# The last adjacency row sum moves to ScalarE, the third norm is cut into three groups, and one mask moves to GpSimd

## The chip, the cores and the metric

The kernel runs on the eight cores of one Trainium2 chip, one graph of the batch per core, with no exchange between cores. The time is the device time of the slowest core in microseconds. Each core has TensorE (PE, matmuls into PSUM), VectorE (DVE), ScalarE (ACT), GpSimd (POOL) and SyncE (SP, here only an issuer of transfers). They run on their own instruction queues and meet at semaphores.

## The reference

The input is x, 1024 nodes by 128 features, and a weighted adjacency matrix, 1024 by 1024, for each graph. Four graph layers follow one another. Each is `x = x + layer(relu(layernorm(x)), adj)`:

- layer 0: aggregate with adj, add (1 + eps) h, a two-layer perceptron 128 to 256 to 128
- layer 1: `deg = sum(adj + I)`, `d = deg ** -0.5`, aggregate with `d adj d`, a linear map, relu
- layer 2: eight-head attention; the edge weight adj times a head weight is added to the scores, and entries with adj = 0 are masked out
- layer 3: four graph-attention heads, mixed with a softmax over the adjacency row itself, then elu and a mean over heads

The part that matters here:

```python
deg = jnp.sum(adj_hat, axis=-1)                       # layer 1: one row sum per node
d_inv_sqrt = jnp.where(deg > 0, deg ** (-0.5), 0.0)
h = jnp.maximum(_layernorm(x, axis=-1), 0.0)          # ahead of each layer
scores = jnp.where(adj_mask[:, None], scores, -jnp.inf)   # layer 2: the mask
coefs_adj = jax.nn.softmax(adj_seq, axis=-1)          # layer 3: row maxima, exp row sums
```

## The kernel before

Nodes are laid on 128 partitions in T = 8 tiles. `adjN[:, t, :]` holds row tile t of adj (128 rows by 1024), `adjT` the transposed matrix, `x` and `hN` the features and the normalised features by tile. Work is written out by hand, engine by engine, and each engine runs its list strictly in order; a semaphore wait holds everything behind it on that engine.

The norms. `LN_GROUPS[i]` cuts the eight tiles of norm i (0 to 3) into groups. For each group VectorE runs `statistics` (L1134 to L1143: one bn_stats and one bn_aggr per tile, then variance + eps, which releases GpSimd), GpSimd runs `norm` (L448 to L451: the power -0.5), VectorE runs `coefficients` (L1145 to L1150), and ScalarE runs `normalise` (L523) on tiles up to 5. Tiles 6 and 7 are always done by VectorE in `last_tiles` (L1152 to L1157), behind the last group's coefficients. Norm 2, the third, has two groups of four tiles and is written by `layer_norm` (L1159 to L1168); its `meanwhile` is VectorE's mask 4 (L1282).

The degrees of layer 1. `sum_row` on VectorE (L1198) and `row_sum` on ScalarE (L546) give the row sums: VectorE those of tiles 0, 1, 2 and 7, ScalarE those of 3 to 6. `degrees(g)` (L1207 to L1214) waits for ScalarE's sums by `plain_sum` and prepares a group, GpSimd's `degree_power(g)` (L453 to L456) takes the power, `inverse_degrees(g)` (L1216 to L1219) multiplies, and `coefficients(1, g, with_degree=True)` multiplies once more (L1149) before it releases ScalarE (L1150). `max_row` (L1202) takes the row maxima for layer 3: that of row 0 stands between `degrees(2)` and `inverse_degrees(2)` (L1254), the other seven behind the norm (L1261).

GpSimd's list in this stretch (L485 to L499): the powers, masks 0 to 3 (`mask`, L458: 0 where adj has an entry, -1e30 where not, as bf16), the two powers of norm 2, then seven zero fills (L499) that wait for `k_part` and the masks. VectorE makes masks 4 to 7 (L1263 to L1269): 4 in norm 2, 5 and 6 at L1285 and L1286, 7 at L1344. Mask t is written into the first half of row t - 1 of `adjN`, so mask t must stand behind mask t - 1, which reads that row, and behind ScalarE's exponential sum of it (`adj_sum`). TensorE adds the mask of tile t >= 2 to the scores of each head (L918); `wait_mask` (L344) is the wait for it.

SP waits for each zero fill, then issues the transfer of that head's key rows (L407). VectorE's L1284, L1295 and L1297 take the two halves of the first projection k out of PSUM; L1320 takes the row maxima of tiles 0 and 1 of each head, L1312 folds the others.

Of the kernel before, what the change touches and what calls it, by code (L numbers as in the profile page):

```python
# [24 lines left out]
def graph_layers(nc, x_in, adj_rows, adj_cols, small_in, early_in, late_in, turned_in, out, scratch, shifts, rho_row, sizes):  # L25
# [11 lines left out]
    HT = T // 2  # L37

    LN_ACT = T - 2
    THIRDS, HALVES = [(0, 2), (2, 4), (4, 8)], [(0, 4), (4, 8)]  # L40
    LN_GROUPS = [THIRDS, THIRDS, HALVES, THIRDS]
    ACT_ROWS = (3, 4, 5, 6)
    POOL_MASKS = 4
    WARM = (11, 2, 14, 8, 4, 9, 3)
    assert D == P and NH == 2 and H == 8 and T == 8 and H3 == 4

# [82 lines left out]
    with ExitStack() as ctx:  # L129
# [214 lines left out]
        def wait_mask(eng, t):  # L344
            if t < POOL_MASKS:
                eng.wait_ge(pool_mask, t + 1)
            else:
                eng.wait_ge(mask_ready, t - POOL_MASKS + 1)

        def wait_normalised(eng, i, t):  # L350

# [85 lines left out]
        @block.gpsimd  # L437
        def _(pool):
            nc.gpsimd.memset(ident[:, :], 0.0).then_inc(setup_pool, 1)
            nc.gpsimd.memset(one, 1.0).then_inc(setup_pool, 1)  # L440
            nc.gpsimd.memset(mhalf, -0.5).then_inc(setup_pool, 1)
            nc.gpsimd.memset(minus_one, -1.0).then_inc(setup_pool, 1)
            pool.wait_ge(setup_pool, 4)
            nc.gpsimd.affine_select(out=ident[:, :], in_=ident[:, :], compare_op=ALU.not_equal, fill=1.0,  # L444
                                    base=0, pattern=[[-1, P]], channel_multiplier=1).then_inc(setup_pool, 1)
            pool.wait_ge(setup_pool, 5)

            def norm(i, g):  # L448
                c = slice(*LN_GROUPS[i][g])
                pool.wait_ge(ln_var, group_number(i, g))  # L450
                nc.gpsimd.tensor_tensor(rstd[:, c], ve[:, c], mhalf[:, c], ALU.pow).then_inc(ln_rstd, 1)  # L451

            def degree_power(g):  # L453
                c = slice(*THIRDS[g])
                pool.wait_ge(deg_ok, g + 1)
                nc.gpsimd.tensor_tensor(dpos[:, c], degc[:, c], mhalf[:, c], ALU.pow).then_inc(deg_power, 1)  # L456

            def mask(t):  # L458
                pool.wait_ge(rows_in[t], 16)
                if t:  # L460
                    pool.wait_ge(adj_sum, t)
                    pool.wait_ge(pool_mask, t)
                nc.gpsimd.tensor_scalar(maskN[t], adjN[:, t, :], 0.0, MASKED, ALU.is_equal, ALU.mult).then_inc(pool_mask, 1)

            def penalised_bias(j):
                pool.wait_ge(cols_in[j], 16)
                if j:
                    pool.wait_ge(pm_ready, j)
                apart(pool)
                nc.gpsimd.tensor_scalar(m0[:, :], adjT[:, j, :], 0.0, MASKED, ALU.is_equal, ALU.mult).then_inc(m0_ready, 1)  # L470
                pool.wait_ge(m0_ready, j + 1)
                if j >= 2:
                    pool.wait_ge(pm_used, j - 1)
                s = (j % 2) * 2 * N
                nc.gpsimd.tensor_tensor(pm[:, s:s + N], m0[:, :], adjT[:, j, :], ALU.add)  # L475
                nc.gpsimd.tensor_tensor(pm[:, s + N:s + 2 * N], m0[:, :], adjT[:, j, :], ALU.subtract).then_inc(pm_ready, 1)  # L476

            for g in range(3):
                norm(0, g)
            wait_normalised(pool, 0, LN_ACT - 1)  # L480
            wait_normalised(pool, 0, T - 1)
            pool.wait_ge(small_loaded, 16)
            nc.gpsimd.tensor_tensor(xin[:, :, :], xin[:, :, :], b2r.unsqueeze(1).to_broadcast([P, T, P]), ALU.add).then_inc(x_based, 1)
            penalised_bias(0)
            degree_power(0)  # L485
            norm(1, 0)
            norm(1, 1)
            degree_power(1)
            norm(1, 2)
            degree_power(2)  # L490
            for t in range(POOL_MASKS):
                mask(t)
            for g in range(2):
                norm(2, g)
            pool.wait_ge(k_part, 1)
            for h in range(1, H):
                wait_mask(pool, h)
                pool.wait_ge(adj_sum, h + 1)
                nc.gpsimd.memset(adjN[:, h, HALF:N], 0.0).then_inc(k_zero, 1)  # L499
            pool.wait_ge(mneg_ready, 2)  # L500
            for j in range(1, T):
                penalised_bias(j)


            wait_read(pool, "amax")
            pool.wait_ge(pm_ready, T)
            for j in range(T):
                nc.gpsimd.tensor_tensor(adjT[:, j, :], adjT[:, j, :], amT[:, :], ALU.subtract).then_inc(d_ready, 1)  # L508
            for g in range(3):
                norm(3, g)  # L510


            pool.wait_ge(b3_ready, 1)
            wait_normalised(pool, 3, LN_ACT - 1)
            wait_normalised(pool, 3, T - 1)
            pool.wait_ge(pm_used, T)
            for t in range(T):
                nc.gpsimd.tensor_tensor(hb[:, t, :].rearrange("p (h d) -> p h d", h=H3), b3r,
                                        hN[:, t, :].unsqueeze(1).to_broadcast([P, H3, P]), ALU.add).then_inc(hb_ready, 1)

        @block.scalar
        def _(act):
            def normalise(k, g, src):  # L523
                act.wait_ge(ln_coef, group_number(k, g))
                for t in range(LN_GROUPS[k][g][0], min(LN_GROUPS[k][g][1], LN_ACT)):
                    nc.scalar.activation(hN[:, t, :], src[:, t, :], ACT.Relu, bias=nm[:, t:t + 1],  # L526
                                         scale=rstd[:, t:t + 1]).then_inc(h_ready, 1)
# [18 lines left out]
            def row_sum(t):  # L546
                act.wait_ge(rows_in[t], 16)
                nc.scalar.activation(dump, adjN[:, t, :], ACT.Copy, accum_out=asum[:, t:t + 1]).then_inc(plain_sum, 1)
                act.wait_ge(plain_sum, ACT_ROWS.index(t) + 1)

# [38 lines left out]
            row_sum(5)  # L589
            normalise(1, 1, x)  # L590
            row_sum(6)
            normalise(1, 2, x)
            for t in range(5):
                exp_sum(t)
# [525 lines left out]
        def _(dve):  # L1120
# [13 lines left out]
            def statistics(i, g, src):  # L1134
                a, b = LN_GROUPS[i][g]
                for t in range(a, b):
                    last = V.bn_stats(st[:, t, :], src[:, t, :])
                own(last)
                apart(dve)
                for t in range(a, b):  # L1140
                    last = V.bn_aggr(mv[:, t, :], st[:, t, :])
                own(last)
                V.tensor_scalar(ve[:, a:b], mv[:, a:b, 1], LN_EPS, None, ALU.add).then_inc(ln_var, 1)  # L1143

            def coefficients(i, g, with_degree=False):  # L1145
                c = slice(*LN_GROUPS[i][g])
                dve.wait_ge(ln_rstd, group_number(i, g))
                if with_degree:
                    own(V.tensor_tensor(rstd[:, c], rstd[:, c], dinv[:, c], ALU.mult))  # L1149
                V.scalar_tensor_tensor(nm[:, c], mv[:, c, 0], -1.0, rstd[:, c], ALU.mult, ALU.mult).then_inc(ln_coef, 1)  # L1150
# [8 lines left out]
            def layer_norm(i, src, ready, meanwhile=None):  # L1159
                ready(0)  # L1160
                statistics(i, 0, src)
                ready(1)
                coefficients(i, 0)
                statistics(i, 1, src)
                if meanwhile:
                    meanwhile()
                coefficients(i, 1)
                last_tiles(i, src)  # L1168

            def half_nodes(u):  # L1170
# [36 lines left out]
            def degrees(g):  # L1207

                c = slice(*THIRDS[g])
                if g:  # L1210
                    dve.wait_ge(plain_sum, (0, 1, 4)[g])
                own(V.tensor_scalar(deg[:, c], asum[:, c], 1.0, None, ALU.add))
                V.tensor_scalar(degc[:, c], deg[:, c], 1e-30, None, ALU.max).then_inc(deg_ok, 1)
                own(V.tensor_scalar(deg[:, c], deg[:, c], 0.0, None, ALU.is_gt))  # L1214
# [34 lines left out]
            inverse_degrees(1)  # L1249
            coefficients(1, 1, with_degree=True)  # L1250
            statistics(1, 2, x)
            sum_row(7)
            degrees(2)
            max_row(0)  # L1254
            inverse_degrees(2)
            coefficients(1, 2, with_degree=True)
            last_tiles(1, x)
# [5 lines left out]
            def mask(t):  # L1263
                dve.wait_ge(adj_sum, t)
                if t == POOL_MASKS:
                    dve.wait_ge(pool_mask, t)
                else:
                    dve.wait_ge(mask_ready, t - POOL_MASKS)
                V.tensor_scalar(maskN[t], adjN[:, t, :], 0.0, MASKED, ALU.is_equal, ALU.mult).then_inc(mask_ready, 1)  # L1269
# [13 lines left out]
            dve.wait_ge(k_half, 1)  # L1283
            own(V.tensor_copy(parts[:, 1, 0, 0:HALF], U[uses[("k", 0)][0]][:, 0:HALF]))  # L1284
            mask(5)  # L1285
            mask(6)  # L1286

            def k_bits(k):
                u = wait_full(dve, "k", k)
# [297 lines left out]
```

## Time and profile before

The median of three runs is 307.55 us (307.31 to 307.65). The profiled execution took 307.45 us, of which its slowest core spans 305.7 us from first to last instruction (the eight cores: 303.2 to 305.7 us).

| | busy us | share of the span | instructions |
|---|---|---|---|
| TensorE, matmuls | 282.2 | 92% | 1604 |
| TensorE, weight loads | 158.4 | 52% | 1604 |
| VectorE | 254.7 | 83% | 427 |
| ScalarE | 225.8 | 74% | 277 |
| GpSimd | 128.9 | 42% | 75 |

The stretches of the span, in the order of the layers: 0 to 36 us loading and layer 0, 36 to 50 us the aggregation of layer 1 beside the row maxima, 50 to 64 us the linear map, the third norm and the first projections, 64 to 117 us the maxima of the scores, 125 to 200 us the scores and their exponentials, then layer 3. The busy shares are averages over these, and say little about a single place; the chain of waits and the timelines do. In a timeline row the first number is the start in us from the span's start, the second the duration; a row with x2 merges neighbours of one line, and its duration is that of both.

### The profile page before, as it was taken

How to read it: one execution, taken by the hardware profiler on the slowest of the kernel's cores; microseconds unless marked ns; L12 is line 12 of the kernel's file. 1: busy time of each engine (PE TensorE's matmuls, PEld its weight loads, DVE VectorE, ACT ScalarE, POOL GpSimd, SP SyncE). 2: the span in 40 equal slices, each digit the busy share in tenths (PEclk: the TensorE clock that was granted, in tenths of full speed). 3: DMA queues.
4: the chain of work that ended last, by engine and by line, in shares of the span. 5: the costliest groups of instructions: out<-in, count | busy, mean ns of one | idle time of the engine just before them, and what ended most of it. 6: DMA issues, size and time to landing. Idle time of an engine off the chain costs nothing.

```text
span 305.7 us, 4410 instructions; the slowest of 8 cores (303.2 to 305.7 us)
## 1 busy us (share of the span) xinstructions
PE 282.2 (92%) x1604; PEld 158.4 (52%) x1604; DVE 254.7 (83%) x427; ACT 225.8 (74%) x277; POOL 128.9 (42%) x75
## 2 busy tenths in 40 slices
PE   7999999889999899788998999999998999999992
PEld 7456548534444346511111111157643879999992
DVE  2727899886999999999999999976344979999975
ACT  1766668667997896588888888977687766979612
POOL 1592499330000000799998889993940000000000
PEclk9999999999999999999999999999999999999998
DMA  6999600015799300000000000000004600000001
GB/s 161 342 302 340 225 0 3 0 25 211 112 131 132 41 3 0 3 3 0 0 2 1 0 0 2 1 0 2 0 2 101 175 0 2 1 2 2 0 2 70
DMA packets 7098, 18.34 MB, mean 60 GB/s; under 512 B 914, under 2 KB 1458, under 8 KB 7074
## 3 DMA queue, kind: packets, MB, share of 16 engines
q1 hardware_dynamic: 7076, 18.06, 24.0%
q8 instruction: 13, 0.21, 0.3%
q14 instruction: 9, 0.07, 0.1%
HBM read 15.70 MB, written 2.13 MB: 58 GB/s over the span
## 4 chain that ended last, share of the span: by engine, by line
PE 40%; DVE 40%; issue 10%; DMA 5%; ACT 2%; POOL 1%; SPq 1%; DVEq 0%; POOLq 0%; ACTq 0%
PE U L1091 18%; DVE ring L1369 10%; DVE ring L1312 7%; DVE U L1320 6%; DVE adjN L1369 5%; PE U L776 4%; PE U L1038 3%; DVE stat L1204 3%; DMA adjT<-adj_cols 3%; PE U L753 2%; PE U L1087 2%; DMA misc<-scratch_rho 2%; POOL stat L451 1%; PE U L913 1%; PE U L1044 1%
## 5 line engine op out<-in xcount | busy, mean ns | idle before, releaser
L1091 PEld LDWEIGHTS U<-stacks,ring 128*128 128x128 f32 x512 | 57.6, 192 | 1.4 <-issue 1.2
L1091 PE MATMUL U<-stacks,ring 128*128 128x129 f32 x512 | 57.7, 275 | 0.0
L470 POOL TENSOR_SCALAR m<-adjT 128x1024 f32<-128x1024 f32 x8 | 29.1, 3635 | 54.4 <-DVE mneg L1330 53.2
L531 ACT ACTIVATE ring<-U 128x1024 bf16<-128x1024 f32 x48 | 45.5, 1027 | 7.5 <-PE U L918 3.6
L1369 DVE SCALAR_TENSOR_TENSOR ring<-pm,col,U 128x1024 f32<-128x1024 f32 x40 | 48.3, 1274 | 0.1
L640 ACT ACTIVATE ring<-ring 128x1024 f32<-128x1024 f32 x40 | 42.3, 1057 | 6.2 <-DVE ring L1369 1.5
L753 PE MATMUL U<-stacks 97*128 97x512 bf16 x120 | 36.3, 384 | 8.3 <-DVE ring L1369 5.2
L913 PE MATMUL U<-adjN,misc 128*128 128x512 bf16 x128 | 35.5, 379 | 2.6 <-DVEq L1293 1.5
L1312 DVE TENSOR_TENSOR ring<-ring 128x1536 bf16<-128x1536 bf16 (+2 forms) x40 | 29.6, 755 | 1.9 <-ACT ring L531 1.3
L776 PE MATMUL U<-adjT,hN 128*128 128x512 f32 x64 | 30.0, 598 | 1.0 <-ACT hN L526 0.7
L753 PEld LDWEIGHTS U<-stacks 97*128 97x128 bf16 x120 | 6.8, 97 | 45.3 <-DVE ring L1369 29.2
L918 PE MATMUL U<-adjN,identB 128*128 128x512 bf16 x96 | 28.6, 379 | 0.0
L1369 DVE SCALAR_TENSOR_TENSOR adjN<-pm,col,U 128x1024 f32<-128x1024 f32 x20 | 24.3, 1273 | 0.0
L931 PE MATMUL U<-ring,va 128*32 128x512 f32 x176 | 23.4, 605 | 0.2 <-ACT ring L645 0.2
L640 ACT ACTIVATE adjN<-adjN 128x1024 f32<-128x1024 f32 x20 | 21.1, 1057 | 2.7 <-DVE adjN L1369 0.3
L913 PEld LDWEIGHTS U<-adjN,misc 128*128 128x128 bf16 x128 | 11.7, 98 | 19.6 <-DVE mx L1320 3.2
L799 PE MATMUL U<-ident 128*128 128x128 f32 x142 | 19.9, 295 | 1.6 <-POOL ident L444 1.6
L1504 DVE SCALAR_TENSOR_TENSOR ring<-stacks,td,adjT 128x1024 f32<-128x1024 f32 x16 | 19.8, 1276 | 1.4 <-ACT stacks L704 1.4
L475 POOL TENSOR_TENSOR pm<-m,adjT 128x1024 f32<-128x1024 f32 x8 | 19.0, 2378 | 3.9 <-DVEq L1359 3.5
L799 PEld LDWEIGHTS U<-ident 128*128 128x128 f32 x142 | 19.1, 211 | 2.2 <-POOL ident L444 1.6
L476 POOL TENSOR_TENSOR pm<-m,adjT 128x1024 f32<-128x1024 f32 x8 | 19.1, 2381 | 0.0
L508 POOL TENSOR_TENSOR adjT<-adjT,caT 128x1024 f32<-128x1024 f32 x8 | 18.7, 2387 | 0.1
(189 smaller groups left out, 458.1 us busy)
## 6 DMA issues: line engine op xcount, KB each, us to landing
adjT<-adj_cols SPq DMA_DIRECT2D x8, 512.0 KB, 10.7
adjN<-adj_rows SPq DMA_DIRECT2D x8, 512.0 KB, 17.8
stacks<-scratch_qk_parts SPq DMA_DIRECT2D x12, 256.0 KB, 13.7
scratch_qk_parts<-misc SPq DMA_DIRECT2D x2, 768.0 KB, 4.8
misc<-scratch_rho SPq DMA_DIRECT2D x3, 512.0 KB, 7.1
late_sb<-late SPq DMA_DIRECT2D x1, 900.0 KB, 19.9
xin<-x_tiles SPq DMA_DIRECT2D x2, 256.0 KB, 5.7
tmpT<-scratch_rho SPq DMA_DIRECT2D x1, 512.0 KB, 10.0
```

Source lines behind the costliest of these rows:

```text
L470: nc.gpsimd.tensor_scalar(m0[:, :], adjT[:, j, :], 0.0, MASKED, ALU.is_equal, ALU.mult).then_inc(m0_ready, 1)
L531: freed(nc.scalar.activation(dst, u[:, :], ACT.Copy), *key)
L640: nc.scalar.activation(score_tile(n), score_tile(n), ACT.Exp).then_inc(weights, 1)
L753: last = pe.matmul(half(u, i), lhsT, half(rhs, i), start=True, stop=True)
L776: last = pe.matmul(half(u, k), hN[:, m, :], half(adjT[:, m, :], k), start=(m == 0), stop=(m == T - 1 and k == 0), skip_group_check=True)
L799: pe.matmul(out, ident[:, :], ident[:, :], start=True, stop=True)
L913: last = pe.matmul(half(u, i), parts[:, 0, 0, t * P:(t + 1) * P], half(kh[h], i), start=True, stop=t < DIRECT)
L918: last = pe.matmul(half(u, i), identB[:, :], half(maskN[t], i), start=False, stop=True)
L931: last = pe.matmul(pv[32 * h4:32 * h4 + 32, k * HALF:(k + 1) * HALF], va[:, j, HG * g + h4, :], half(score_tile(b * HG + h4), k), start=(j ...
L1091: return pe.matmul(acc_of(h, t), ring[:, j, t * P:(t + 1) * P], vals[:, j, h, :], start=(j == 0 and t in (0, 3, 6)), stop=(j == T - 1), sk ...
L1312: ins = V.tensor_tensor(f[:, :, 0:width], f[:, :, 0:width], f[:, :, width:2 * width], ALU.max)
L1369: ins = V.scalar_tensor_tensor(score_tile(n), pm[:, bass.ds(sign[h] + (j % 2) * 2 * N, N)], wabs[:, h:h + 1], u[:, :], ALU.mult, ALU.add)
```

## The change

The row sum of tile 7 is taken off VectorE (`sum_row(7)`) and put on ScalarE behind the row sum of tile 6; `degrees(2)` then waits for five of ScalarE's sums, not four. On VectorE the maximum of row 0 now stands ahead of `degrees(2)`. The third norm is cut into groups of four, two and two tiles: `layer_norm` has a third `statistics`, ahead of the coefficients of the second group, and mask 4 stands between the coefficients of the second and the third group; GpSimd has three powers for this norm. Mask 6 moves from VectorE to GpSimd, behind these three powers and ahead of the zero fills, with a wait for VectorE's masks 4 and 5 and for the exponential sums of rows 0 to 5. The waits on masks follow: mask 7 on VectorE waits for GpSimd's fifth mask.

```diff
     LN_ACT = T - 2
-    THIRDS, HALVES = [(0, 2), (2, 4), (4, 8)], [(0, 4), (4, 8)]
-    LN_GROUPS = [THIRDS, THIRDS, HALVES, THIRDS]
-    ACT_ROWS = (3, 4, 5, 6)
-    POOL_MASKS = 4
+    THIRDS = [(0, 2), (2, 4), (4, 8)]
+    LN_GROUPS = [THIRDS, THIRDS, [(0, 4), (4, 6), (6, 8)], THIRDS]
+    ACT_ROWS = (3, 4, 5, 6, 7)
+    POOL_MASKS, LATE_MASK = 4, 6
...
             if t < POOL_MASKS:
                 eng.wait_ge(pool_mask, t + 1)
             else:
-                eng.wait_ge(mask_ready, t - POOL_MASKS + 1)
+                eng.wait_ge(*((pool_mask, POOL_MASKS + 1) if t == LATE_MASK else (mask_ready, (4, 5, 7).index(t) + 1)))
...
             for t in range(POOL_MASKS):
                 mask(t)
-            for g in range(2):
+            for g in range(3):
                 norm(2, g)
+            pool.wait_ge(mask_ready, 2)
+            pool.wait_ge(adj_sum, LATE_MASK)
+            nc.gpsimd.tensor_scalar(maskN[LATE_MASK], adjN[:, LATE_MASK, :], 0.0, MASKED, ALU.is_equal, ALU.mult).then_inc(pool_mask, 1)
             pool.wait_ge(k_part, 1)
...
             row_sum(6)
+            row_sum(7)
             normalise(1, 2, x)
...
                 coefficients(i, 0)
                 statistics(i, 1, src)
+                statistics(i, 2, src)
+                coefficients(i, 1)
                 if meanwhile:
                     meanwhile()
-                coefficients(i, 1)
+                coefficients(i, 2)
                 last_tiles(i, src)
...
                 if g:
-                    dve.wait_ge(plain_sum, (0, 1, 4)[g])
+                    dve.wait_ge(plain_sum, (0, 1, 5)[g])
...
             statistics(1, 2, x)
-            sum_row(7)
+            max_row(0)
             degrees(2)
-            max_row(0)
             inverse_degrees(2)
...
                 if t == POOL_MASKS:
                     dve.wait_ge(pool_mask, t)
+                elif t == LATE_MASK + 1:
+                    dve.wait_ge(pool_mask, POOL_MASKS + 1)
                 else:
                     dve.wait_ge(mask_ready, t - POOL_MASKS)
...
             mask(5)
-            mask(6)
```

## Rows read from the trace of the kernel before

**Rows 1.** The chain that ended last, in order of time: start, us, what.

```profile
49.01 1.14 DVE stat L1204
...
59.85 0.55 PE U L791 x3
```

**Rows 2.** Windows: length, busy of PE, PEld, DVE, ACT, POOL, clock, DMA share, GB/s.

```profile
73.40:117.00 43.60, 42.09 (x193) 18.28 (x192) 42.84 (x68) 38.71 (x43) 0.00 (x0) 1.00 0.65 99
```

**Rows 3.** Timeline of VectorE, end of the second norm.

```profile
35.65 1.21 DVE L1200 TENSOR_REDUCE stat<-adjN 128x1 f32<-128x1024 f32 x1
...
37.10 0.17 DVE L1213 TENSOR_SCALAR stat<-stat 128x4 f32<-128x4 f32 x1
...
38.70 0.79 DVE L1219 TENSOR_TENSOR stat<-stat 128x4 f32<-128x4 f32 x1
39.53 0.16 DVE L1149 TENSOR_TENSOR stat<-stat 128x4 f32<-128x4 f32 x1
39.73 0.16 DVE L1150 SCALAR_TENSOR_TENSOR stat<-mv,stat 128x4 f32<-128x4 f32 x1
```

**Rows 4.** Timeline of ScalarE: row sums, exponential sums, tiles of the norms.

```profile
35.11 1.04 ACT L548 ACTIVATE ring<-adjN 128x1024 f32<-128x1024 f32 x1
36.05 0.19 ACT L548 ACTIVATION_READ_ACCUMULATOR ring<-adjN 128x1 f32 x1
39.98 0.88 ACT L526 ACTIVATE hN<-x,stat 128x128 f32<-128x128 f32 x2 [3.74 <-DVE stat L1150]
...
42.54 1.15 ACT L566 ACTIVATE ring<-adjN,stat 128x1024 f32<-128x1024 f32 x1 [0.54 <-DVE stat L1205]
...
43.85 1.15 ACT L566 ACTIVATE ring<-adjN,stat 128x1024 f32<-128x1024 f32 x1
...
58.92 0.88 ACT L526 ACTIVATE hN<-x,stat 128x128 f32<-128x128 f32 x2 [0.45 <-DVE stat L1150]
```

**Rows 5.** Timeline of GpSimd: the last degree power and mask 0.

```profile
37.35 1.01 POOL L456 TENSOR_TENSOR stat<-stat,col 128x4 f32<-128x4 f32 x1 [0.52 <-DVE stat L1213]
38.44 3.64 POOL L463 TENSOR_SCALAR mask<-adjN 128x1024 bf16<-128x1024 f32 x1
```

**Rows 6.** Timeline of VectorE in the first 17 us, small steps of the setup.

```profile
12.77 2.02 DVE L1189 TENSOR_SCALAR col<-small_sb 128x8 f32<-128x8 f32 x1
14.83 0.17 DVE L1190 TENSOR_TENSOR col<-small_sb,col 128x8 f32<-128x8 f32 x1
15.03 0.90 DVE L1191 TENSOR_SCALAR col<-col 128x8 f32<-128x8 f32 x1
```

**Rows 7.** Timeline of GpSimd over the same time.

```profile
12.42 2.35 POOL L483 TENSOR_TENSOR xin<-xin,small_sb 128x1024 f32<-128x1024 f32 x1 [1.29 <-ACT hN L526]
14.85 3.65 POOL L470 TENSOR_SCALAR m<-adjT 128x1024 f32<-128x1024 f32 x1
```

**Rows 8.** Timeline of GpSimd: powers of two and four columns, zero fills.

```profile
32.21 0.70 POOL L451 TENSOR_TENSOR stat<-stat,col 128x2 f32<-128x2 f32 x1 [1.53 <-DVE stat L1143]
...
57.30 1.39 POOL L451 TENSOR_TENSOR stat<-stat,col 128x4 f32<-128x4 f32 x1 [2.42 <-DVE stat L1143]
63.66 2.85 POOL L499 MEMSET adjN<- 128x512 f32 x6 [4.97 <-DVE misc L1291]
```

**Rows 9.** Timeline of VectorE: statistics of two and four tiles, third norm.

```profile
31.06 0.48 DVE L1137 BATCH_NORM_STATS2 st<-x 128x6 f32<-128x128 f32 x2
...
32.04 0.16 DVE L1212 TENSOR_SCALAR stat<-stat 128x2 f32<-128x2 f32 x1
...
55.63 0.86 DVE L1137 BATCH_NORM_STATS2 st<-x 128x6 f32<-128x128 f32 x4
...
57.13 0.69 DVE L1269 TENSOR_SCALAR adjN<-adjN 128x1024 bf16<-128x1024 f32 x1
58.73 0.16 DVE L1150 SCALAR_TENSOR_TENSOR stat<-mv,stat 128x4 f32<-128x4 f32 x1 [0.90 <-POOL stat L451]
...
62.26 0.75 DVE L1297 TENSOR_SCALAR adjN<-U,headm 128x512 bf16<-128x512 f32 x1
```

## Prediction

> **What bounds the kernel now.** I began with the chain of waits, because shares of busy time mix stages. From 36 to 50 us it lies on VectorE almost alone: a row sum, the small steps of the degrees, then eight row maxima, of which the last ends at 50.2 just ahead of the third norm [rows 1]. Later the chain lies on the second half of the projections for q and k, whose transposes start at 59.85. From 73.4 to 117 us VectorE is busy 42.84 of 43.60 us [rows 2], so what the front gains or loses arrives at the end one for one: nothing in between has slack to swallow it. The change touches only what lies ahead of 73 us. I therefore read the timelines of VectorE, ScalarE and GpSimd side by side over two places: the end of the second norm (35 to 41 us) and the third norm (55 to 63 us). The span is 305.7 us in the table of the profile, the run was 307.45, the median is 307.55; the sum is made against 307.45.
>
> **Part 1, row sum 7 to ScalarE.** VectorE loses one reduction: 35.65 to 36.86, 1.21 us [rows 3]. If that were the path, it would be a gain of 1.25 with the gap behind it. But the degrees of tiles 4 to 7 need this sum. ScalarE's row sum 6 starts at 35.11 and its accumulator has been read at 36.24 [rows 4], so 1.13 us for one. Two neighbouring sums of exponentials are 1.31 us from start to start (42.54, 43.85) with 1.15 us of work [rows 4]; a plain sum has 1.05, so 1.21, and row sum 7 runs from 36.32 to 36.32 + 1.13 = 37.45. VectorE has by then done the maximum of row 0, which is moved ahead (35.65 to 37.04), and stands idle. With 0.1 us of signalling (VectorE's L1150 ended at 39.89, ScalarE started at 39.98 [rows 3, 4]) the degrees start at 37.55, where they started at 36.90 (0.20 ahead of L1213) [rows 3]. L1213 then runs 37.75 to 37.94 and the power, which follows it by 0.06 and takes 1.01 (37.29, 37.35) [rows 3, 5], ends at 39.01. Before, row 0's maximum covered this power; now nothing does.
>
> **What meets VectorE behind the power.** GpSimd starts mask 0 at 38.44, 0.08 behind the power's end [rows 5]. VectorE's product with two operands in SBUF at 38.70 (L1219) took 0.79 us, where its sisters take 0.16 (L1149, L1150) [rows 3]. The same is seen once more, early: GpSimd's tensor_scalar of the same size starts at 14.85, VectorE's L1190 at 14.83 still takes 0.17, and the next, at 15.03, takes 0.90 [rows 6, 7]. The two stalled ones end at GpSimd's start + 1.05 and + 1.08, and what follows at 39.53, while the mask still runs, has its usual length (0.16 for L1149) [rows 3]. So I read: a 128x1024 tensor_scalar of GpSimd shuts out VectorE instructions with two SBUF inputs, and tensor_scalars within SBUF, for its first 0.9 us and not after. The Trainium skill (SBUF — State Buffer, Who interferes with whom) says that the two engines share a port pair under an exclusive lock, kept for the whole instruction. The first half agrees; L1189, 2.02 us long inside GpSimd's L483, agrees with both halves [rows 6, 7]; for the masks the measured 0.9 of 3.64 us decides against the second half.
>
> In the changed kernel mask 0 starts at 39.09. L1219 can start at 39.05 (a power of four columns releases VectorE 0.04 after its end: 57.30 + 1.39, then 58.73 [rows 8, 9]), so it slips in as L1190 did, to 39.21; L1149 then stands in the shut time and ends at 39.09 + 1.08 = 40.17; L1150 runs 40.21 to 40.37. Before, it ended at 39.89 [rows 3]. Part 1 costs **+0.48 us**. Bounds: if L1219 itself is caught it ends at 40.14 and L1150 at 40.54, +0.65; if nothing is caught L1150 ends at 39.61, -0.28. I take the caught L1149 since both rows that show the situation show a stall. Everything behind waits for this step: ScalarE's tiles 4 and 5, TensorE's aggregation from tile 4, VectorE's last tiles and the seven maxima. ScalarE's extra 1.21 us costs it nothing: it was idle 3.74 us ahead of 39.98 [rows 4].
>
> **Part 2, the third norm in three groups.** Statistics of four tiles take 55.63 to 57.13 = 1.50 from start to start; two tiles take 31.06 to 32.04 = 0.98 [rows 9]. Two groups of two take 1.96, +0.46 on VectorE, and one more coefficient step takes 0.08 (start to start). In times of before: group 1's variance is out at 56.7, its power (two columns, 0.70 [rows 8]) ends at 57.48, the coefficients run at 57.59 without a wait, mask 4 from 57.67 to 58.36 (0.69) [rows 9]. Group 2's variance is out at 57.68, so its power starts at 57.76, under mask 4. Before, the power under mask 4 took 1.39, not 1.01: it ended 0.87 behind the mask's end (57.82) [rows 8, 9]. Two columns need 0.31 less, so it ends 0.56 behind 58.36, at 58.92. With 0.1 of signalling the last coefficients run at 59.02, where they ran at 58.73: the last two tiles are **0.3 later**, although the middle two can be 0.45 earlier (ScalarE starts them at 58.92 now, released by the last coefficients, after 0.45 us of idling [rows 4]). TensorE now starts three transposes at 59.85, released by tiles 5 to 7 together, 0.55 us [rows 1]. After: tiles 4 and 5 are done early, tiles 6 and 7 are out at about 60.15, two transposes take 0.37, from 60.2 to 60.57, against 60.40. Part 2 costs **+0.17 us**. Bounds: if the power gets its columns in ahead of mask 4 (they are to start within 0.01 us of each other) the last coefficients come at about 58.5, and TensorE's transposes run without the wait that now stands ahead of 59.85, which is worth less than one transpose (0.55 / 3 = 0.18): -0.15; the upper end is another 0.1 of signalling, +0.3.
>
> **Part 3, mask 6 to GpSimd.** VectorE loses 0.69 us ahead of the first key product (a mask as at 57.13 [rows 9]). The next instruction but one, at 62.26, reads the second half of k, which TensorE delivers at 62.2, two products behind the transposes [rows 1, 9]. So the 0.69 becomes idle time: 0. On GpSimd mask 6 is queued behind the last power and waits for mask 5, at about 61.5; 3.63 us bring it to 65.2. Behind it stand the six zero fills, which started at 63.66 and took 2.85 us [rows 8]; they move to 65.2 to 68.1, the key rows' transfers on SP's queue with them, 1.5 us later. The seventh fill is held by mask 7 as before, and TensorE wants the first key rows only behind all of head 0, at about 73. It wants mask 6 in the seventh tile of head 0, at about 71. This costs nothing; if the cover were gone it would be at most that 1.5. A second meeting is possible: the key product behind mask 5 reads and writes SBUF alone and follows the mask directly, ahead of GpSimd's start by some 0.1 us; if mask 6 came first, that product would end at +1.05, about 62.6, and the chain would lose 0.2.
>
> **The sum.** +0.48 + 0.17 + 0 = +0.65 us, 307.45 to **308.1 us**; range of this case alone 307.8 to 308.4.
>
> **The rivals.** (A) *The shut time does not bite at the degrees*: for it speaks that the instructions are within 0.05 us of each other, against it both rows with a stall. -0.28 and between -0.15 and +0.17: 307.0 to 307.4, take 307.2. (B) *Caught at each meeting*: L1219 itself (+0.65), the upper end of part 2 (+0.3) and the key product (+0.2) give 308.6; this decides from the point where GpSimd's mask is first by a few hundredths. (C) *Faster*: VectorE's work is what counts, and ScalarE's sum is in time. Then 1.25 is gained at the row sum, less 0.5 of VectorE in part 2: 306.7. It would need ScalarE's sum 0.9 us earlier, or a maximum long enough to cover it; [rows 4] speak against it, and the degrees' power would still stand bare. (D) *The lock lasts a whole mask*: L1149 would be held until mask 0 ends at 39.09 + 3.63 = 42.7, 2.8 us later than before: 310.4. The 0.79 us of L1219 inside a 3.64 us mask speaks against it. By the Trainium skill's rule on the exclusive lock (SBUF — State Buffer, Who interferes with whom), carried to its end, this would be so. (E) The order is not changed as the text says, or the profile's shortest differences mean nothing: 307.5.
>
> **How the numbers follow.** Forecast 0.55, A 0.20, B 0.12, C 0.06, D 0.02, E 0.05. A measurement of this kernel can tell about 0.2%, 0.6 us, from no change; the border to slower is at 308.17, just above the forecast, so I split the forecast's case: 0.28 of it within and 0.27 over. Slower: 0.27 + 0.12 + 0.02 = 0.41. Faster: C and 0.03 of A, 0.09. Same: the rest, 0.50. The range leaves out C, D and a part of B: 307.0 to 308.7. Two cases of opposite sign hold most of it; the likeliest one's own range is 307.8 to 308.4.
>
> **What would show it.** In the changed profile: ScalarE's fifth row sum ends at about 37.45, and VectorE is idle ahead of L1212 and again ahead of L1219 (0.5 and 1.0 us); either L1149 or L1219 is 0.8 to 1.1 us long (rival A: both 0.16); VectorE's last coefficients of the second norm end 0.5 us later. In the third norm the last power is about 1.2 us long and VectorE waits about 0.7 us for it. The instruction behind the key product waits for TensorE. The stretch from 73 to 117 us keeps its length. I am wrong if VectorE comes to the third norm earlier than 50.28, or if a stage behind 73 us changes its length.

## The result and the profile after

The changed kernel took 308.33 us, the kernel before on the same chips 307.65 us (medians of 13 runs each). The ratio is 1.0022 with an interval of 1.0013 to 1.003: slower by 0.7 us. The prediction had said 308.1, +0.65; its border between no change and slower, 0.2%, lies at 308.27 on these chips, just under the result: barely on the slower side, to which the prediction had given 0.41, against 0.50 for no change. In some executions of any of these kernels the cores of one die take some per cent longer at a lower granted clock (326.03 us once among these 13); the ratios leave them out, the medians do not. The profiled run took 308.53 us, of which its slowest core, core 1, spans 306.8.

The page of the changed kernel:

```profile
span 306.8 us, 4415 instructions; the slowest of 8 cores (303.7 to 306.8 us)
...
PE 283.9 (93%) x1604; PEld 160.7 (52%) x1604; DVE 253.7 (83%) x427; ACT 227.1 (74%) x279; POOL 132.9 (43%) x77
```

VectorE gave up 1 us of work (254.7 to 253.7), ScalarE took 1.3 and GpSimd 4.0, as the change says, and the kernel still became slower. The chain of waits shows where: what was a 1.21 us reduction followed by short steps on VectorE is now a path through three engines.

```profile
36.25 1.16 ACT ring L551 x2
...
37.89 1.02 POOL stat L456
38.99 1.04 DVE stat L1225
...
58.31 1.15 POOL stat L451
```

The timeline of VectorE at these places (lines of the code have moved by 4 to 7: L1149 is now L1153, L1150 is L1154, L1219 is L1225, L1213 is L1219):

```profile
37.43 0.17 DVE L1218 TENSOR_SCALAR stat<-stat 128x4 f32<-128x4 f32 x1 [0.42 <-ACT ring L551]
...
38.99 1.03 DVE L1225 TENSOR_TENSOR stat<-stat 128x4 f32<-128x4 f32 x1 [1.12 <-POOL stat L456]
40.06 0.16 DVE L1153 TENSOR_TENSOR stat<-stat 128x4 f32<-128x4 f32 x1
40.26 0.16 DVE L1154 SCALAR_TENSOR_TENSOR stat<-mv,stat 128x4 f32<-128x4 f32 x1
...
58.21 0.69 DVE L1276 TENSOR_SCALAR adjN<-adjN 128x1024 bf16<-128x1024 f32 x1
59.48 0.16 DVE L1154 SCALAR_TENSOR_TENSOR stat<-mv,stat 128x2 f32<-128x2 f32 x1 [0.58 <-POOL stat L451]
...
61.24 0.69 DVE L1276 TENSOR_SCALAR adjN<-adjN 128x1024 bf16<-128x1024 f32 x1
61.85 0.35 DVE L1301 TENSOR_SCALAR adjN<-misc,headm 128x512 bf16<-128x512 bf16 x1
62.95 0.75 DVE L1303 TENSOR_SCALAR adjN<-U,headm 128x512 bf16<-128x512 f32 x1 [0.75 <-PE U L891]
```

Against [rows 3] there are two new pieces of idle time, 0.42 and 1.12 us, and the product of `inverse_degrees` takes 1.03 us where it took 0.79. Its coefficients end at 40.42, 39.89 before. The mask removed ahead of the key product has left 0.75 us of waiting for TensorE.

GpSimd (mask 0 is L463, mask 6 L497, the zero fills L502) and ScalarE (its row sums L551):

```profile
37.89 1.01 POOL L456 TENSOR_TENSOR stat<-stat,col 128x4 f32<-128x4 f32 x1 [1.10 <-DVE stat L1219]
38.98 3.64 POOL L463 TENSOR_SCALAR mask<-adjN 128x1024 bf16<-128x1024 f32 x1
...
57.33 0.70 POOL L451 TENSOR_TENSOR stat<-stat,col 128x2 f32<-128x2 f32 x1 [1.91 <-DVE stat L1147]
58.31 1.14 POOL L451 TENSOR_TENSOR stat<-stat,col 128x2 f32<-128x2 f32 x1 [0.28 <-DVE stat L1147]
62.03 3.67 POOL L497 TENSOR_SCALAR adjN<-adjN 128x1024 bf16<-128x1024 f32 x1 [2.58 <-DVE adjN L1276]
```

```profile
36.25 1.06 ACT L551 ACTIVATE ring<-adjN 128x1024 f32<-128x1024 f32 x1
37.21 0.19 ACT L551 ACTIVATION_READ_ACCUMULATOR ring<-adjN 128x1 f32 x1
40.52 0.88 ACT L529 ACTIVATE hN<-x,stat 128x128 f32<-128x128 f32 x2 [3.12 <-DVE stat L1154]
```

Mask 0 starts at 38.98, the product at 38.99: it is the product itself that meets the mask, and it ends at the mask's start + 1.04. The last power of the third norm starts under mask 4 (58.21 to 58.90) and takes 1.14 us; two columns without a mask take 0.70. TensorE transposes tiles 0 to 3 at 56.99, and the last four come two at a time:

```profile
56.99 1.40 PE L795 MATMUL U<-ident,hN 128*128 128x128 f32 x4 [0.70 <-ACT hN L529]
...
60.04 0.38 PE L795 MATMUL U<-ident,hN 128*128 128x128 f32 x2
60.67 0.44 PE L795 MATMUL U<-ident,hN 128*128 128x128 f32 x2 [0.25 <-DVE hN L1161]
```

The windows of core 1, columns as in [rows 2]:

```profile
73.40:117.00 43.60, 42.09 (x194) 18.26 (x192) 42.17 (x68) 38.73 (x43) 0.00 (x0) 1.00 0.68 105
125.00:130.00 5.00, 4.37 (x20) 3.48 (x21) 4.15 (x4) 3.99 (x4) 4.92 (x2) 0.70 0.01 3
```

The first is the stretch where nothing should change. The second is particular to this core in this run: the granted clock is 0.70 there, a mixture of the full level (2.4 GHz, 1.00) and the half one (1.2 GHz), and from the first to the ninth of the mixed scores of layer 2 (L1375, the scores with the weighted adjacency added), around that spell, this core needs 1.4 us longer than the other seven. That spell is not the change's: the same kernel run again (e10, below) has it on no core, while single cores of other kernels here have it too, at 0.79 from 123 to 131 us (two each of e5 and e6, one each of e4, e7 and e9).

### A measure of the front that does not depend on the slowest core

The slowest core's span depends on which core meets such a spell, and its start on the loads. To price parts of 0.2 us I read one distance on VectorE on every core: from the start of the statistics of four tiles in the second norm (L1137, L1141 after: 34.11 on core 1) to the start of the first maximum of the scores (L1320, L1326 after: 64.64). After: 30.53. It is the same on all eight cores within 0.03 us of the figure given, 0.04 in e2, unless a text below says otherwise. The kernel before has 29.79. **The change costs 0.74 us in the front.** The next head's maximum follows 9.43 us later in both.

### The profile page after: what moved, and what is told of

It is laid out like the page before. It is cut to its first block, busy times and chain, and to the rows that moved or that the text cites. A ratio compares the mean times of both kernels' runs of the same rounds, so it can differ in the third digit from the quotient of the medians.

```text
span 306.8 us, 4415 instructions; the slowest of 8 cores (303.7 to 306.8 us)
## 1 busy us (share of the span) xinstructions
PE 283.9 (93%) x1604; PEld 160.7 (52%) x1604; DVE 253.7 (83%) x427; ACT 227.1 (74%) x279; POOL 132.9 (43%) x77
## 4 chain that ended last, share of the span: by engine, by line
PE 45%; DVE 39%; issue 9%; ACT 2%; DMA 2%; POOL 2%; DVEq 0%; POOLq 0%; ACTq 0%
PE U L1095 18%; DVE ring L1375 8%; DVE ring L1318 7%; DVE U L1326 6%; DVE adjN L1375 5%; PE U L780 4%; PE U L803 4%; PE U L757 3%; PE U L1042 3%; DVE stat L1210 3%; PE U L1091 2%; DMA misc<-scratch_rho 1%; POOL stat L451 1%; PE U L935 1%; PE U L917 1%
## 5 line engine op out<-in xcount | busy, mean ns | idle before, releaser
L1375 DVE SCALAR_TENSOR_TENSOR ring<-pm,col,U 128x1024 f32<-128x1024 f32 x40 | 48.4, 1278 | 1.2 <-PE U L757 1.0
L757 PE MATMUL U<-stacks 97*128 97x512 bf16 x120 | 37.0, 391 | 8.2 <-DVE ring L1375 5.0
L1375 DVE SCALAR_TENSOR_TENSOR adjN<-pm,col,U 128x1024 f32<-128x1024 f32 x20 | 24.3, 1278 | 0.0
L803 PE MATMUL U<-ident 128*128 128x128 f32 x142 | 21.8, 314 | 1.6 <-POOL ident L444 1.6
L803 PEld LDWEIGHTS U<-ident 128*128 128x128 f32 x142 | 21.3, 230 | 2.5 <-POOL ident L444 1.6
L451 POOL TENSOR_TENSOR stat<-stat,col 128x2 f32<-128x2 f32 (+1 forms) x12 | 10.2, 852 | 21.2 <-DVE stat L1147 21.2
```

The source lines that it names most:

```text
L757: last = pe.matmul(half(u, i), lhsT, half(rhs, i), start=True, stop=True)
L803: pe.matmul(out, ident[:, :], ident[:, :], start=True, stop=True)
L1375: ins = V.scalar_tensor_tensor(score_tile(n), pm[:, bass.ds(sign[h] + (j % 2) * 2 * N, N)], wabs[:, h:h + 1], u[:, :], ALU.mult, ALU.add)
```

## The experiments

### Each part alone, and the whole again

The sum part is put into the kernel before by itself (twice, e1 and e9), then the groups, then the mask; and the changed kernel is run again (e10) on the same chip as e9.

```diff
 # e1, e9: the sum alone
-    ACT_ROWS = (3, 4, 5, 6)
+    ACT_ROWS = (3, 4, 5, 6, 7)
...
-            sum_row(7)
+            max_row(0)
             degrees(2)
-            max_row(0)
             inverse_degrees(2)
 # e2: the groups alone
-    LN_GROUPS = [THIRDS, THIRDS, HALVES, THIRDS]
+    LN_GROUPS = [THIRDS, THIRDS, [(0, 4), (4, 6), (6, 8)], THIRDS]
 # e3: the mask alone
+            pool.wait_ge(mask_ready, 2)
+            pool.wait_ge(adj_sum, LATE_MASK)
+            nc.gpsimd.tensor_scalar(maskN[LATE_MASK], ...)
...
             mask(5)
-            mask(6)
```

> Part 1 alone on the kernel before: row sum 7 on ScalarE, maximum of row 0 ahead of the degrees. Measure: the distance on VectorE from the last statistics of the second norm (34.15 us before) to the first score maximum (63.94), 29.79 us before and 30.53 in the changed kernel. My theory: the late sum and the meeting with mask 0 cost 0.55 to 0.6 of the 0.74, so 30.35 here, and the time is about 0.55 us (0.18%) over the kernel before; the product of the degrees (L1225 in the changed kernel) is 1.03 us long again. Rival, that the time lost comes from the third norm: 29.8 here and no change of time.

> Part 2 alone: the third norm in groups of four, two and two, mask 4 between the second and third coefficients. My theory: +0.17 us of distance (29.96), the last power about 1.14 us long because mask 4 of VectorE is under way, VectorE idle 0.6 us for it; time within 0.1% of before. Rival, that three groups bring the middle tiles earlier and so gain: 29.4 to 29.6.

> Part 3 alone: mask 6 on GpSimd behind the powers. My theory: 0.69 us less work on VectorE turns into idle time ahead of the second key product, which waits for TensorE; distance 29.79, and the time is the same within 0.1%. Rival, that VectorE is the bound there: -0.69 us. Rival on the other side, that the zero fills, 1.5 us later behind the mask, hold up the key rows of the first heads: the stretch from the first score maximum to the second head's first gets longer than its 9.43 us.

> Part 1 alone once more, since the first run of it left too few undisturbed times. Theory: distance 30.36 again, and 0.57 us (0.19%) over the kernel before. Rival: the lengthened front is given back later, and the time is that of before.

> The changed kernel on the same chip as the other two, to set it beside them. Theory: distance 30.53, time 0.74 us (0.24%) over the kernel before, and 0.17 over part 1 alone. The mean over the eight cores, which a single core's spell of low clock moves less than the slowest core, is to be longer by the same 0.7 us; if it is longer by 0.3 or less, part of the front's loss is given back later.

| kernel | distance, us | against before | time, ratio to before (interval) |
|---|---|---|---|
| before | 29.79 | | |
| sum alone (e1, e9) | 30.36, 30.36 | +0.57 | e9: 1.0017 (1.0005 to 1.003) |
| groups alone (e2) | 29.96 | +0.17 | 0.9993 (0.9981 to 1.0006) |
| mask alone (e3) | 29.80 | +0.01 | 0.9993 (0.9977 to 1.001) |
| changed again (e10) | 30.51 | +0.72 | 1.0032 (1.0018 to 1.0045) |

The parts add up: 0.57 + 0.17 + 0.01 = 0.75 against 0.74 for the whole (0.72 in e10). e1 has no ratio and says nothing of time. Only the sum's cost is larger than what a time can resolve, and its time agrees in sign: e9 took 308.23 us, the kernel before 307.57. The sum alone (e9) shows the same rows as the whole change:

```profile
37.46 0.17 DVE L1213 TENSOR_SCALAR stat<-stat 128x4 f32<-128x4 f32 x1 [0.41 <-ACT ring L548]
...
39.02 1.03 DVE L1220 TENSOR_TENSOR stat<-stat 128x4 f32<-128x4 f32 x1 [1.12 <-POOL stat L456]
```

and the groups alone the same long power and the same wait behind it. GpSimd, then VectorE, of e2:

```profile
58.51 1.14 POOL L451 TENSOR_TENSOR stat<-stat,col 128x2 f32<-128x2 f32 x1 [0.28 <-DVE stat L1143]
```

```profile
59.68 0.16 DVE L1150 SCALAR_TENSOR_TENSOR stat<-mv,stat 128x2 f32<-128x2 f32 x1 [0.59 <-POOL stat L451]
```

In e3 VectorE waits 0.81 us for TensorE where mask 6 was, and the distance does not move: the mask stood in the shadow of the projection.

### Mask 0 out of the way of the degrees

Is the length of the product caused by mask 0, and how much of the cost is that? Mask 0 needs nothing of the norm. In e4 (changed kernel) and e5 (kernel before) it stands ahead of GpSimd's first degree power.

```diff
             penalised_bias(0)
+            mask(0)
             degree_power(0)
...
-            for t in range(POOL_MASKS):
+            for t in range(1, POOL_MASKS):
                 mask(t)
```

> The changed kernel, with GpSimd's mask 0 moved ahead of its first degree power (about 23 us, where GpSimd is idle for 3.3 us), so that nothing of GpSimd runs beside the products of the degrees. My theory, that 0.87 us of the 1.03 us product is the meeting with mask 0: the product takes 0.16, distance 30.53 - 0.87 = 29.66, and the time falls by 0.8 to 0.9 us against the changed kernel, to 0.1 or 0.2 below the kernel before. Rival, that the late sum alone is the loss (the product is long for another reason, its wait for the power): the product keeps 1.03 and the distance 30.53.

> The kernel before with one move: GpSimd's mask 0 stands ahead of its first degree power, at about 23 us. My theory: the product of the degrees (L1219, 0.79 us) met mask 0 already in the kernel before, so it falls to 0.16 and the distance from 29.79 to 29.16 us; the time falls by 0.63 us (0.2%). Together with the 29.65 us of the changed kernel with the same move this prices the late sum without any meeting: 29.65 - 0.17 (three groups) - 29.16 = 0.32. Rival, that the powers of the third norm are then held up by masks 1 to 3 on GpSimd: part of the gain is lost ahead of the first group's coefficients.

VectorE and GpSimd of e4:

```profile
39.41 0.16 DVE L1226 TENSOR_TENSOR stat<-stat 128x4 f32<-128x4 f32 x1 [1.12 <-POOL stat L456]
```

```profile
24.20 3.63 POOL L463 TENSOR_SCALAR mask<-adjN 128x1024 bf16<-128x1024 f32 x1
...
38.30 1.01 POOL L456 TENSOR_TENSOR stat<-stat,col 128x4 f32<-128x4 f32 x1 [1.08 <-DVE stat L1220]
```

VectorE of e5:

```profile
38.82 0.15 DVE L1220 TENSOR_TENSOR stat<-stat 128x4 f32<-128x4 f32 x1
```

In both the product is back at its usual 0.15 to 0.16. The distances are 29.65 (e4) and 29.16 (e5). The early mask holds GpSimd's first degree power back by about a microsecond (27.58 in e5, 26.60 before), but that power still ends ahead of the step that needs it. So the meeting with mask 0 costs 30.53 - 29.65 = 0.88 us in the changed kernel and 29.79 - 29.16 = 0.63 us in the kernel before, which paid for it all along. Without any meeting the changed kernel is still 0.49 behind: 0.17 for the groups, and 0.32 for the late sum and the power that no maximum covers. The cost of the sum splits: **0.32 us of waiting and 0.25 us of a longer meeting.** The meeting is longer because the product starts 0.01 behind the mask, where before it started 0.26 behind it (38.70 against 38.44) and sat through that much less of the hold. In time, e5 took 307.35 us against 308.01 (0.9983, 0.9962 to 1.0004), and e4 was at 0.9988 (0.9973 to 1.0002): two times on the faster side that alone would decide nothing. The mean over the cores' spans in e5 is 304.55, in the kernel before on that chip 305.18: -0.63, the same as the distance.

### How long is the mask's grip? The mask in two halves

In e8 mask 0 of the changed kernel is made in two instructions of 512 columns.

```diff
+                if t == 0:
+                    nc.gpsimd.tensor_scalar(maskN[t][:, 0:HALF], adjN[:, t, 0:HALF], ...)
+                    nc.gpsimd.tensor_scalar(maskN[t][:, HALF:N], adjN[:, t, HALF:N], ...).then_inc(pool_mask, 1)
```

> The changed kernel with mask 0 as two instructions of 512 columns each. It asks how long the meeting lasts. If VectorE is shut out while GpSimd reads its whole input, the 1.03 us product falls to about 0.6 (0.43 us for 512 columns less). If it were a fixed time from the start of an instruction, the product keeps 1.03; if the lock lasted a whole instruction, it would be about 2 us here and would have been over 3.6 in the changed kernel.

GpSimd and VectorE of e8, core 1:

```profile
38.80 1.94 POOL L464 TENSOR_SCALAR mask<-adjN 128x512 bf16<-128x512 f32 x1
40.80 1.92 POOL L465 TENSOR_SCALAR mask<-adjN 128x512 bf16<-128x512 f32 x1
```

```profile
38.82 0.61 DVE L1229 TENSOR_TENSOR stat<-stat 128x4 f32<-128x4 f32 x1 [1.12 <-POOL stat L456]
...
39.86 0.96 DVE L1163 TENSOR_SCALAR hN<-x,stat 128x128 f32<-128x128 f32 x2
40.85 0.70 DVE L1165 TENSOR_SCALAR hN<-hN 128x256 f32<-128x256 f32 x1
```

The shut time goes with the columns: the product takes 0.61 instead of 1.03. But there are two masks now, and the second one takes its share: L1165 starts 0.05 behind it and takes 0.70 instead of 0.29, and L1163, which runs over the end of the first half, takes 0.96 instead of 0.60 (its second piece starts at 40.12 and is held to 40.82). That is -0.42 + 0.41 + 0.36 = +0.35. The distance is 30.86 on six cores, 0.33 more than with the mask in one piece, though the product itself is 0.42 shorter. On cores 1 and 3 it is 31.9 to 32.0; more on this in the last section. e8 ran once, in 309.61 us, which is no measure of its time.

### The mask held behind the coefficients

In e11 the kernel before keeps its place for mask 0, but GpSimd first waits for the last coefficients of the second norm.

```diff
             degree_power(2)
+            pool.wait_ge(ln_coef, 6)
             for t in range(POOL_MASKS):
```

> The kernel before, with mask 0 of GpSimd held until VectorE's last coefficients of the second norm. It removes the meeting in the other way, by a wait. The product L1219 falls to 0.16 as with the early mask, but the four masks, 3.81 us each from start to start, now start at 39.3 and end at 54.4, where the third norm's first variance is out at 53.1; so the power comes at 54.5, its coefficients at 55.5 and not 54.9. Theory: the whole 0.63 us is lost again to this new wait, distance 29.8 against 29.16 with the early mask, time as before. Rival: the stall alone counts, 29.16.

VectorE and GpSimd of e11, core 5:

```profile
38.67 0.15 DVE L1220 TENSOR_TENSOR stat<-stat 128x4 f32<-128x4 f32 x1
...
39.26 1.42 DVE L1156 TENSOR_SCALAR hN<-x,stat 128x128 f32<-128x128 f32 x2
...
53.80 0.60 DVE L1144 TENSOR_SCALAR stat<-mv 128x4 f32<-128x4 f32 x1
```

```profile
39.31 3.64 POOL L463 TENSOR_SCALAR mask<-adjN 128x1024 bf16<-128x1024 f32 x1 [0.98 <-DVE stat L1151]
...
50.75 3.63 POOL L463 TENSOR_SCALAR adjN<-adjN 128x1024 bf16<-128x1024 f32 x1 [0.18 <-POOL adjN L463]
```

The product is free (0.15), and the meeting has only moved: it now catches the next tensor_scalars in SBUF, VectorE's last tiles, which take 1.42 us instead of 0.60: the first piece starts 0.05 ahead of the mask and is caught all the same (1.17). I had expected 29.8 for this kernel, and because the powers behind the masks would come late. It is 30.03 on four cores, and the powers were not what set it: -0.63 for the product, +0.82 for the last tiles and +0.05 on a two-input step at 51.58 (0.75 instead of 0.69), in the first 0.9 us of mask 3, make +0.24. On the other four it is 31.2 to 31.4 (last section). The time is 308.71 us, 1.0038 (1.0025 to 1.0051). The row at 53.80 is a third case: it starts 0.58 ahead of the end of mask 3 (54.38) and takes 0.60 instead of 0.17. So a mask holds these steps in a first part and once more near its end. The late hold need not delay the queue: the row at 53.80 has its follower at 53.88 as usual, where in e8 the follower of L1163 had to wait.

Not every VectorE step is held, and the kernel before shows it. Mask 1 starts at 42.27, and a tensor_scalar of one column that starts 0.02 behind it has its usual 0.15 us. GpSimd, then VectorE:

```profile
42.27 3.63 POOL L463 TENSOR_SCALAR adjN<-adjN 128x1024 bf16<-128x1024 f32 x1 [0.18 <-POOL mask L463]
```

```profile
42.29 0.15 DVE L1205 TENSOR_SCALAR stat<-stat 128x1 f32<-128x1 f32 x1
```

The same step in the first 0.8 us of a GpSimd mask is never longer in any of the profiles, and the row maxima beside it (tensor_reduce) keep their 1.21. The prediction's reading, every tensor_scalar within SBUF, is too wide; the narrowest one seen held has four columns (L1144 above).

### Mask 4 behind the norm, and a kernel made of the findings

e6 is the changed kernel with mask 4 behind the whole third norm instead of in front of its last coefficients. e7 is built from all that was read: the row sum stays on VectorE, mask 0 goes early, the third norm has its three groups with mask 4 behind them, mask 6 is GpSimd's.

```diff
-            layer_norm(2, x, ready=add_lin1, meanwhile=lambda: mask(POOL_MASKS))
+            layer_norm(2, x, ready=add_lin1)
+            mask(POOL_MASKS)
```

> The changed kernel, with VectorE's mask 4 behind the last tiles of the third norm and no longer between the second and third coefficients. My theory, that the last power (1.14 us) is held by mask 4: it takes 0.70, the last tiles come 0.4 to 0.5 us earlier, TensorE's four transposes run without a gap, and the distance falls from 30.53 by about 0.3 us to 30.2. Rival, that TensorE is bound by the tiles of ScalarE: 30.5.

> What the theory makes of the parts: the kernel before with three groups, mask 6 on GpSimd, mask 0 early and mask 4 behind the last tiles; row sum 7 stays on VectorE. Theory: distance 29.16 - 0.17 = about 29.0 us, 0.8 us below before and 1.5 below the changed kernel, time about 0.25% below before. Rival, that mask 5 and the casts, now later on VectorE, hold up the second key product, so that the distance stays at 29.16 or above.

GpSimd's last power in e6, and then VectorE's coefficients behind the same power in e7:

```profile
58.00 0.70 POOL L451 TENSOR_TENSOR stat<-stat,col 128x2 f32<-128x2 f32 x1 [0.29 <-DVE stat L1147]
```

```profile
58.68 0.16 DVE L1154 SCALAR_TENSOR_TENSOR stat<-mv,stat 128x2 f32<-128x2 f32 x1 [0.74 <-POOL stat L451]
```

Without the mask the power takes 0.70 instead of 1.14. The distance of e6 is 30.08, 0.45 shorter than after (I expected 30.2), and of e7 28.87, 0.92 shorter than before (29.0 expected): 0.63 from mask 0, and 0.29 from the groups with mask 4 behind them (+0.17 - 0.45 = -0.28 from e2 and e6). e6's time is 307.99, 0.9997 (0.9979 to 1.0014). **e7 takes 307.15 us against 308.01, 0.9975 (0.9957 to 0.9993)**, and so is ahead of the kernel before by a quarter of a per cent, and of the changed one (1.0022 and 1.0032 on other chips); its cores' mean span is 1.02 us shorter than that of the kernel before.

## Why the prediction was right, and where it was not

**The frame held, but not one for one.** The stretch from 73.4 to 117 us keeps its pace (9.43 us from one head's maximum to the next) and the clock at 1.00; nothing behind 73 us swallowed the front's loss as a whole. Of e10's 0.72 us in front, the mean over the cores' spans shows 0.40 (305.31 against 304.91) and the median time more; the mean suggests that a part is given back. I can name 0.2 of it: from the first mixed scores of layer 2 (L1369) to the end of that stage it is 78.7 us in the kernels before, e5, e7 and e11 and 78.5 in the changed one, e1 to e4, e6, e9 and e10, on the cores that meet no spell there, the fifth of these scores coming 4.77 us behind the first (4.83 in e2) instead of 4.96 (e8 scatters, 78.6 to 79.2). It does not go with the front's loss: e3, with none, has it too. Why is open. The prediction had named a stage behind 73 us of another length as a sign of being wrong; by these 0.2 us the sign is there, and the front does not arrive at the end one for one. The front's +0.74 less 0.2 is +0.54; that the medians' +0.68 lies beside the forecast +0.65 is in part luck.

**Part 1, timing.** The row sum was to end at 37.45 and ends at 37.40; the idle time ahead of the degrees was to be 0.5 and is 0.42, that ahead of the product 1.0 and is 1.12. If nothing were caught, the prediction had -0.28 against before; e4 without the groups gives 29.48 - 29.79 = -0.31. The rival of a faster kernel falls here: the sum and the bare power wait as the rows of ScalarE said.

**Part 1, the step that missed: which instruction is caught.** The prediction let L1219 (now L1225) slip in ahead of mask 0 and put the stall on L1149, for +0.48. The trace shows L1225 caught, 1.03 us long, and L1153 at its usual 0.16. The reason is a borrowed 0.04 us. I took the release behind a power from L1150, a scalar_tensor_tensor, which starts 0.02 to 0.04 us after the power's end. The instruction that waits here is a plain product, a tensor_tensor, and it starts 0.09 to 0.11 after it (37.89 + 1.01 = 38.90, product at 38.99), while mask 0 starts 0.08 behind the power. So the mask is first by 0.01 us. It goes with the instruction that waits, not with the line of the power. GpSimd and then VectorE of the kernel before:

```profile
29.98 0.70 POOL L451 TENSOR_TENSOR stat<-stat,col 128x2 f32<-128x2 f32 x1 [2.65 <-DVE stat L1143]
...
32.88 0.70 POOL L456 TENSOR_TENSOR stat<-stat,col 128x2 f32<-128x2 f32 x1
```

```profile
30.79 0.16 DVE L1149 TENSOR_TENSOR stat<-stat 128x2 f32<-128x2 f32 x1 [0.37 <-POOL stat L451]
...
33.68 0.16 DVE L1219 TENSOR_TENSOR stat<-stat 128x2 f32<-128x2 f32 x1 [0.46 <-POOL stat L456]
```

The product L1149 starts 0.11 behind L451, the product L1219 0.10 behind L456; on all eight cores of all the profiles both kinds keep to their range. The right figure stood in the trace of the kernel before. The upper bound for this case was +0.65, and +0.57 was measured (e1, e9): the term was mis-sized by 0.09, and the case that I had ranked second in this place came true. The bound is 0.08 too high mostly because the degrees start 0.03 behind ScalarE's sum, where 0.1 was reckoned.

**Part 2** is +0.17 as worked out, and by the steps worked out: the power was to take 1.2 and takes 1.14, the wait behind it 0.7 and is 0.58, and the transposes go in two pairs. e2 alone gives +0.17.

**Part 3** is nothing, with 0.75 us of waiting for TensorE where the mask was, and e3 confirms it. The key product is 0.35 us long and slips in ahead of mask 6 (61.85 against 62.03), so rival B's last term is absent. The fills are at 65.76 where 65.2 was read, without a trace in the second head (9.43).

**The sum.** +0.57 + 0.17 + 0 = +0.74, 0.09 above the forecast; +0.68 in the medians. Rival A, no meeting, is refuted by the 1.03 us. Rival B was right in its first term alone. Rival C, faster, fell with the waits of part 1. Rival E, an order that doesn't change, fell with the new rows. Rival D, a grip as long as the mask, is refuted by L1153 and L1154 at 0.16 us inside mask 0: 310.4 was not to be seen. The Trainium skill (SBUF — State Buffer, Who interferes with whom) speaks of an exclusive lock kept for the whole instruction; the traces here show the exclusion, but for two parts of a mask, about 0.9 us behind its start and a few tenths before its end, and with 0.43 us less of the first for half the columns. The measurement decides.

## What to carry to other kernels

Moving a reduction off the busiest engine gains only if nothing behind it waits for its result; here the result came later and uncovered a power behind it. When an instruction of another engine starts at almost the same time as a small step on the path, count both orders as cases, and take the release time from a row of the very instruction that waits, not from one like it. Before tuning around such a meeting, look whether the long instruction can stand somewhere else: mask 0 needed nothing here, and moving it was worth more than what the change was about.

## What the runs showed of the hardware that was not expected

- A 128x1024 tensor_scalar of GpSimd (3.64 us) holds VectorE's two-input instructions within SBUF, and its wider tensor_scalars there (the narrowest seen has four columns), twice: for about 0.9 us behind its start, and near its end (0.60 us instead of 0.17 for a step of four columns in e11, 0.96 instead of 0.60 in e8). A tensor_scalar of one column (0.15 us) and the reductions (1.21 us) are not held. Halving the mask's columns shortens the first hold and doubles the number of meetings.
- In the other direction GpSimd's small power is held by VectorE's 0.69 us mask: 1.14 instead of 0.70 for two columns.
- A VectorE tensor_tensor starts 0.09 to 0.11 us behind the GpSimd power that it waits for, a scalar_tensor_tensor 0.02 to 0.04.
- A spell at a lower clock on some cores of one program. In e8 and e11 TensorE is idle for 1.13 to 1.18 us ahead of its transposes of tiles 0 to 3; in all the other kernels here, on every core, it is 0.69 to 0.71. These two kernels alone have the long distances: 31.9 to 32.0 on cores 1 and 3 of e8, 31.2 to 31.4 on four cores of e11. Cores 0 and 5 of e11 start each group of transposes and projections from 50 to 59 us within 0.01 us of each other, and then core 5's granted clock falls to the half level (0.50, 1.2 GHz) and core 0's stays full (1.00, 2.4 GHz). TensorE of e11, core 5, and then its windows of two us:

```profile
56.65 1.39 PE L792 MATMUL U<-ident,hN 128*128 128x128 f32 x4 [1.18 <-ACT hN L527]
```

```profile
56.00:58.00 2.00, 1.24 (x6) 0.71 (x7) 1.82 (x10) 1.65 (x4) 0.49 (x1) 1.00 0.00 0
58.00:60.00 2.00, 2.00 (x11) 1.42 (x10) 1.03 (x5) 1.47 (x3) 0.90 (x1) 0.70 0.00 0
60.00:62.00 2.00, 2.00 (x6) 1.19 (x5) 1.22 (x3) 0.35 (x2) 0.00 (x0) 0.50 0.01 4
```

  and those of core 0 over the same time:

```profile
58.00:60.00 2.00, 2.00 (x12) 1.16 (x10) 1.03 (x6) 1.47 (x3) 0.90 (x1) 1.00 0.00 0
60.00:62.00 2.00, 1.95 (x8) 1.05 (x8) 1.86 (x4) 1.10 (x3) 0.00 (x0) 1.00 0.01 4
```

  That the longer idling brings the fall about is suggested by these two kernels, not shown: nothing was tried on it, and four of the eight cores of e11 and six of e8 did not fall.
